# First units of an attention and feed-forward kernel: the first mask bias on GpSimd, four low halves of keys left out, side work given out anew

## The chip, the cores and the metric

The kernel runs on the 8 cores of one Trainium2 chip. Every core works on 1024 rows of one batch (two cores share a batch of 2048) with its own copy of all weights, and the cores exchange nothing. The metric is the device time of the slowest core in microseconds (us).

## What is computed

Cross attention with 16 heads of 32 columns over 154 keys, then a feed-forward block whose two layers each have a mixture of three LoRA experts. The reference, cut to what matters:

```python
x = x + _L0_xattn_ref(_layernorm(x), ctx_1024, ctx_1024, mask, Wq, Wk, Wv, Wo)
x = x + _L0_ffn_ref(_layernorm(x), W1, b1, A1, B1, R1, W2, b2, A2, B2, R2)

# attention                                    # feed-forward layer ("mole")
q = einsum('bsd,hdk->bhsk', queries, Wq)       gates = softmax(einsum('bsd,de->bse', x, Rw))
attn = einsum('bhsk,bhtk->bhst', q, k)         z = einsum('bsd,edr->ebsr', x, A)
attn = attn / sqrt(32)                         zg = z * gates
attn = where(mask == 0, -inf, attn)            return x @ W + b + einsum('ebsr,erh->bsh', zg, Bm) / 8
p = softmax(attn); o = einsum('bhst,bhtk->bhsk', p, v); out = o @ Wo.T
```

x is (4, 2048, 512), the context (4, 154, 512), the hidden layer 2048 wide, all in float32.

## The kernel before

**Split products.** Float32 operands are split into a high half, rounded to the format that TensorE multiplies in one pass (fp32r), and a low half, the rest. A product is then three passes: high x high, high x low and low x high. ScalarE makes nearly all high halves (`copy`), VectorE the low halves (`less`, the whole minus the high half), and GpSimd a part of those whose operands lie in SBUF. This is the side work that tables at the head of the kernel give out.

**Units.** A core's rows are two tiles of 512 rows, a tile four blocks of 128 rows, and the heads are four groups of four. A unit is one block with one group: 32 units, the first tile's being 0 to 15. For unit u TensorE makes the scores (`score`, L573, 4 matmuls in two pairs), VectorE adds the mask's bias, scales and takes the top (`read_scores`, L1478), ScalarE takes the exponentials (`exps`, L1123), VectorE inverts the sums (L1487), GpSimd normalises (`normalise`, L1872 and L1874), and three units later TensorE transposes the probabilities (L583, L586), of which ScalarE and VectorE make the halves pT.

**Stages.** In the units' gaps TensorE takes stages from the table PLAN: M (column means of Wq, L638, which centre the weights so that the layer norm's mean need not be taken off), K (keys of a group), Q (queries of a tile and group, whole or in halves 0 and 1), V (values), PV (probabilities times values), Y (output projection), X (transposed normalised rows). What a stage made in unit u is taken by ScalarE and VectorE in unit u + 1. Other tables say in which unit ScalarE (PREPARE_HI), VectorE (PREPARE_LO) and GpSimd (POOL, POWERS) do side work: halves of weights (wq, wk, wv, wo, wf), of the LoRA parts (ar; b1s and b2s from b), of xT (the next tile), row statistics (stats, ln), the reciprocal roots (rstd, L1803). Each engine works its list strictly in order, so an instruction that waits holds up all behind it.

**The start.** SyncE issues the loads in a fixed order: wq0, ctx, wk0, four pieces of xT, a row block, the mask of the first tile (L492), then the other weights. TensorE first runs warming matmuls on a constant (`warm`, L907), whose numbers are in WARM: before M0, after M0, after K0 and after Q(0,0); WARM_IN can put some behind the scores of a unit. Then come K0 and Q(0,0). ScalarE and VectorE write the keys of group 0 straight into place: each head has two copies, one for the half of the contraction with q's high half and one for the half with q's low half. That makes 8 high halves (L1019) and 8 low halves (L1322) of 32x154. `key0_lo` releases the first pair of score matmuls, `lo["K"]` the second. Then VectorE takes the statistics of the first row block, the two low halves of qT, and turns the first tile's mask into a bias (L1406). The keys of groups 1 to 3 go through k_parts and are placed by DMA and GpSimd: SyncE waits for K1's low half (L503), issues 4 placings, the second tile's mask and b_raw (L509).

**After the units** comes the tail, and the feed-forward block: six blocks of Strassen products with matmuls of 512 and 270 columns, which the change does not touch.

Of the kernel before, what the change touches and what calls it, by code (L numbers as in the profile page):

```python
# [17 lines left out]
ALU = mybir.AluOpType  # L18
# [12 lines left out]
HG = P // DK  # L31
# [24 lines left out]
WHOLE = 2  # L56
# [17 lines left out]
BEFORE = [("M", 0), ("K", 0), ("Q", 0, 0, WHOLE)]  # L74
PLAN = {
    0: [("M", 1), ("K", 1), ("K", 2)],
    1: [("M", 2)],
    2: [("Q", 0, 1, WHOLE)],
    3: [("K", 3)],
    4: [("Q", 0, 2, WHOLE)],  # L80
    6: [("V", 0), ("V", 1)],
    7: [("Q", 0, 3, 0), ("Q", 0, 3, 1)],
    9: [("PV", 0, 0, WHOLE)],
    11: [("PV", 0, 1, 0)],
    12: [("PV", 0, 1, 1)],
    13: [("Q", 1, 0, 0)],
    14: [("Q", 1, 0, 1)],
    15: [("Q", 1, 1, 0), ("PV", 0, 2, 0)],
    16: [("PV", 0, 2, 1)],
    18: [("Q", 1, 1, 1)],  # L90
    19: [("Q", 1, 2, 0), ("PV", 0, 3, WHOLE)],
# [16 lines left out]


PREPARE_HI = {  # L110
    0: [("wq", 1), ("wk", 3)],
    1: [("wq", 2), ("wv", 0), ("wv", 1), ("wv", 2)],
    3: [("wv", 3), ("wq", 3), ("lora", 0)],
    4: [("lora", 1)],
    5: [("lora", 2)],
    8: [("lora", 3)],
    9: [("xT", 1, 0)],
    10: [("xT", 1, 1), ("xT", 1, 2)],
    12: [("xT", 1, 3)],
    13: [("wo", 0)],  # L120
    14: [("wo", 1)],
    15: [("wo", 2)],
    18: [("wo", 3)],
    29: [("wf", 0)],
# [1 line left out]
}  # L126

PREPARE_LO = {
    0: [("centre", 1), ("stats", 0, 1), ("wq", 1), ("stats", 0, 2)],
    1: [("centre", 2), ("stats", 0, 3), ("wq", 2)],  # L130
    2: [("centre", 3)],
    5: [("wq", 3), ("lora", 0)],
    9: [("mask", 1)],
    10: [("xT", 1, 0)],
    11: [("xT", 1, 1)],
    12: [("stats", 1, 0)],
    13: [("stats", 1, 1)],
    15: [("stats", 1, 2)],
    18: [("stats", 1, 3)],
    22: [("ln", 0, "stats")],  # L140
    23: [("ln", 1, "stats")],
    24: [("ln", 0, "norm")],
    25: [("ln", 2, "stats")],
    26: [("ln", 1, "norm"), ("ln", 3, "stats")],
    28: [("ln", 2, "norm")],
    29: [("ln", 3, "norm")],
}

POWERS = {
    0: [("stats", 0, 1), ("stats", 0, 2)],  # L150
    1: [("stats", 0, 3), ("wk", 3)],
    13: [("stats", 1, 0), ("stats", 1, 1)],
    15: [("stats", 1, 2)],
    17: [("stats", 1, 3)],
}
POOL = {
    0: [("key1",)],
    1: [("wv", 0), ("wv", 1)],
    2: [("wv", 2)],
    3: [("wv", 3)],  # L160
    5: [("lora", 1)],
    6: [("lora", 2)],
    7: [("lora", 3)],
    10: [("xT", 1, 2)],
    11: [("xT", 1, 3)],
    14: [("wo", 0)],
    15: [("wo", 1)],
    16: [("wo", 2)],
    19: [("wo", 3)],
    20: [("y", 0)],  # L170
    21: [("ln", 0)],
    22: [("y", 1), ("ln", 1)],
    23: [("y", 2), ("y", 3)],
    26: [("ln", 2)],
    27: [("ln", 3)],
    29: [("wf", 0)],
    31: [("wf", 1)],
}
# [47 lines left out]
def build(nc, xT, x, ctx, mask, Wq, Wk, Wv, Wo, Wf, AR12, Bb, out):  # L226
    with ExitStack() as stack:
# [12 lines left out]
        stats = mem.place("stats", [P, 6], F32)  # L240
# [11 lines left out]
        ar = mem.place("ar", [P, C + 2, ARW], F32R)  # L252
# [21 lines left out]
        wq = mem.place("wq", [P, G, 2, C, P], F32R)  # L274
# [10 lines left out]
        wo = mem.place("wo", [P, 2, C, D], F32R)  # L285
# [187 lines left out]
        def key_blocks(g):  # L473


            for h in range(HG):
                for half in range(2):
                    first = half * HALF + h % 2 * DK
                    yield (keys[first:first + DK, g, h // 2, :, h % 2 * KEYS:(h % 2 + 1) * KEYS],
                           slice(h * DK, (h + 1) * DK))  # L480

        with nc.Block() as block:
# [836 lines left out]
            def _(dve):  # L1319
# [89 lines left out]
                def take(a):  # L1409
# [593 lines left out]
```

## Time and profile before

| | before |
|---|---|
| median of three runs | 358.46 us (357.94 to 374.68) |
| profiled execution, its own time | 358.25 us |
| its span on the slowest core (core 6) | 356.4 us |
| spans of all cores | 352.5 to 356.4 us |
| TensorE (PE) busy, share of the span | 337.5 us, 95% |
| VectorE (DVE) | 268.2 us, 75% |
| ScalarE (ACT) | 178.7 us, 50% |
| GpSimd (POOL) | 126.3 us, 35% |
| chain that ended last, by engine | PE 72%, DVE 10%, ACT 6%, DMA 5%, issue 3%, POOL 2% |

Busy time counts from an instruction's start to its end; matmuls are pipelined, so the busy time of TensorE shows that it had work, not that it ran at its peak. The chain that ended last is followed back from the last instruction, at each step to what released it. In a row on a stretch, each busy time is followed by the number of instructions in brackets, and behind the clock stand the DMA engines' busy share and GB/s. The clock (PEclk) is the one granted to TensorE as a share of 2.4 GHz. One run of the three, 374.68 us, had a lower clock on one die and is left out of comparisons.

### The profile page before, as it was taken

The numbers are of one execution on the slowest core, as the hardware profiler recorded it, in microseconds if no ns is written. First come the engines' busy times: TensorE is split into PE (matmuls) and PEld (weight loads), VectorE is DVE, ScalarE is ACT, GpSimd is POOL, SyncE is SP. The second block draws the span as 40 slices with busy tenths as digits, with TensorE's granted clock in tenths as the row PEclk, the third lists the DMA queues.
The fourth block names the chain that finished last, engine by engine and source line by source line (L and its number), as shares of the span: only waits on it lengthen the run. The fifth ranks groups of instructions, "written<-read, shape, count | busy, mean of one in ns | idle before, by whom it ended". The sixth has DMA issues, their size and how long they took to land.

```text
span 356.4 us, 5970 instructions; the slowest of 8 cores (352.5 to 356.4 us)
## 1 busy us (share of the span) xinstructions
PE 337.5 (95%) x1931; PEld 293.0 (82%) x1931; DVE 268.2 (75%) x713; ACT 178.7 (50%) x501; POOL 126.3 (35%) x160
## 2 busy tenths in 40 slices
PE   7679998999999999999889999999999999999996
PEld 7567886778888777888558899899898999999874
DVE  3789699998979995489579769296593874946746
ACT  1768899999978898226443142032330323212120
POOL 9147958777665665146500400300302003000000
PEclk9889999999999999999999999999999999999999
DMA  7961808300003011106000100303003011020006
GB/s 149 305 238 38 196 6 241 115 2 0 1 3 123 1 53 66 59 1 185 2 0 11 51 0 0 123 0 111 13 2 121 2 60 62 2 66 0 0 2 235
DMA packets 14703, 23.56 MB, mean 66 GB/s; under 512 B 3568, under 2 KB 5872, under 8 KB 14192
## 3 DMA queue, kind: packets, MB, share of 16 engines
q1 hardware_dynamic: 14672, 23.17, 21.9%
q8 instruction: 16, 0.26, 0.3%
q14 instruction: 15, 0.12, 0.1%
HBM read 20.28 MB, written 2.10 MB: 63 GB/s over the span
## 4 chain that ended last, share of the span: by engine, by line
PE 72%; DVE 10%; ACT 6%; DMA 5%; issue 3%; POOL 2%; SPq 1%; DVEq 0%; POOLq 0%; ACTq 0%
PE banks L893 22%; PE banks L731 22%; PE banks L660 15%; PE banks L888 3%; DMA b_raw<-Bb 3%; DVE probs L1478 3%; ACT probs L1123 2%; PE banks L573 2%; PE banks L753 2%; DMA ctx_raw<-ctx 2%; PE banks L583 2%; PE banks L703 1%; DVE xrow L1656 1%; DVE pT L1322 1%; SPq L506 1%
## 5 line engine op out<-in xcount | busy, mean ns | idle before, releaser
L893 PEld LDWEIGHTS banks<-w2s,hid 128*128 128x128 f32 x576 | 76.3, 189 | 2.6
L893 PE MATMUL banks<-w2s,hid 128*128 128x270 f32 x576 | 77.5, 289 | 0.0
L1918 POOL TENSOR_TENSOR w_raw<-w_raw 128x256 f32<-128x256 f32 x28 | 22.0, 786 | 119.3 <-DMA w_raw<-Wf 117.6
L1656 DVE TENSOR_TENSOR xrow<-banks,xrow 128x540 f32<-128x540 f32 (+1 forms) x64 | 45.0, 710 | 19.0 <-PE banks L893 18.5
L1216 ACT ACTIVATE hid<-hid_raw 128x512 fp32r<-128x512 f32 x32 | 20.1, 632 | 75.8 <-DVE hid_raw L1538 75.8
L1123 ACT ACTIVATE probs<-probs,neg_top 128x154 f32<-128x154 f32 x128 | 52.6, 419 | 3.0 <-DVE neg_top L1478 2.9
L731 PE MATMUL banks<-xops,w1s 128*128 128x512 f32 x210 | 52.6, 392 | 0.0
L731 PEld LDWEIGHTS banks<-xops,w1s 128*128 128x128 f32 x210 | 38.7, 188 | 7.2
L1478 DVE CUSTOM_DVE_ANT_0 probs<-banks,bias,rstd 128x154 f32<-128x154 f32 x128 | 40.6, 373 | 3.5 <-PE banks L573 2.1
L1538 DVE TENSOR_TENSOR hid_raw<-banks,sum 128x512 f32<-128x512 f32 x32 | 21.8, 684 | 27.3 <-PE banks L753 27.1
L1872 POOL TENSOR_TENSOR normed<-probs,inv_total 128x512 f32<-128x512 f32 x32 | 33.5, 1046 | 22.8 <-DVE inv_total L1487 22.5
L573 PE MATMUL banks<-keys,qT 128*128 128x308 f32 x128 | 27.3, 322 | 5.3 <-DVE qT L1322 2.6
L573 PEld LDWEIGHTS banks<-keys,qT 128*128 128x128 f32 x128 | 20.3, 188 | 12.1 <-DVE neg_top L1478 6.4
L1019 ACT ACTIVATE sum<-banks 128x512 f32<-128x512 f32 x9 | 5.4, 597 | 43.1 <-PE banks L731 43.1
L660 PE MATMUL banks<-xnT,wq 128*128 128x512 f32 x96 | 25.1, 405 | 0.0
L1123 ACT ACTIVATION_READ_ACCUMULATOR probs<-probs,neg_top 128x1 f32 x128 | 25.1, 196 | 0.0
L660 PE MATMUL banks<-pT,vals 128*128 128x512 f32 x96 | 24.5, 399 | 0.5 <-DVE pT L1322 0.5
L1322 DVE TENSOR_TENSOR pT<-banks,pT 128x512 fp32r<-128x512 f32 x32 | 21.9, 683 | 3.2 <-ACT pT L1019 2.9
L1592 DVE SCALAR_TENSOR_TENSOR hid<-hid_raw,hid 128x512 fp32r<-128x512 f32 x32 | 21.9, 700 | 2.3 <-ACT hid L1216 1.4
L660 PE MATMUL banks<-wo,oT 128*128 128x512 f32 x96 | 23.3, 395 | 0.0
L731 PE MATMUL banks<-xnT,w1s 128*128 128x512 f32 x84 | 21.9, 396 | 0.5 <-DVE xrow L1656 0.5
L660 PEld LDWEIGHTS banks<-pT,vals 128*128 128x128 f32 x96 | 17.4, 188 | 4.3 <-DVE pT L1322 0.9
(150 smaller groups left out, 611.9 us busy)
## 6 DMA issues: line engine op xcount, KB each, us to landing
w_raw<-Wf SPq DMA_DIRECT2D x16, 512.0 KB, 4.2
out<-xrow SPq DMA_DIRECT2D x8, 256.0 KB, 2.2
wq_raw<-Wq SPq DMA_DIRECT2D x4, 256.0 KB, 11.4
wk_raw<-Wk SPq DMA_DIRECT2D x4, 256.0 KB, 10.7
xT_raw<-xT SPq DMA_DIRECT2D x4, 256.0 KB, 8.4
xrow<-x SPq DMA_DIRECT2D x4, 256.0 KB, 11.4
wv_raw<-Wv SPq DMA_DIRECT2D x1, 1024.0 KB, 15.1
xT_raw<-xT SPq DMA_DIRECT2D x1, 1024.0 KB, 7.3
```

Of the source, the lines that this page charges most:

```text
L573: last = pe.matmul(score_bank[p][:, 0:PAIR], qT[:, g % 2, p, s * P:(s + 1) * P], keys[:, g, p, j, :], start=(j == HI), stop=(j == LO))
L660: last = pe.matmul(place[:, 0:cols], *pairs[n], start=(n == 0), stop=(n == len(pairs) - 1))
L731: last = pe.matmul(place[:, :], weights(i, c), moving(k, c), start=(start and n == 0), stop=(read and n == 5))
L893: done = pe.matmul(y_place(p, t, s)[:, half, 0:DZ // 2], rows, w2(p, i, b)[:, cols], start=(i == 0 and m == 0), stop=(i == 1 and m == 2))
L1123: last = nc.scalar.activation(own, own, ACT.Exp, bias=neg_top[:, u % DEPTH, h:h + 1], scale=-1.0, accum_out=total[:, u % DEPTH, h:h + 1])
L1322: return nc.vector.tensor_tensor(place, whole, raw(high), ALU.subtract)
L1478: last = nc.vector.tensor_tensor_reduce(out=probs[:, u % DEPTH, h, :], in0=score_bank[h // 2][:, cols], in1=bias[:, t, s, :], scale=rstd[: ...
L1538: nc.vector.tensor_tensor(place[:, :], psum[:, :], other[:, :], ALU.add).then_inc(done, 1)
L1592: nc.vector.scalar_tensor_tensor(out=hid(p, block)[:, LO, :], in0=whole(p, block), scalar=0.0, in1=raw(hid(p, block)[:, HI, :]), op0=ALU.m ...
L1656: nc.vector.tensor_tensor(rows, psum, rows, ALU.add).then_inc(y2_added, 1)
L1872: nc.gpsimd.tensor_tensor(own[:, 0:HG * P].rearrange("p (h k) -> p h k", h=HG), probs[:, u % DEPTH, :, 0:P], inv.to_broadcast([P, HG, P]), ...
L1918: nc.gpsimd.tensor_tensor(own[:, to, :], own[:, one, :], own[:, two_, :], op).then_inc(w1_sums, 1)
```

## The change

1. `take(("K", 0))` on VectorE makes four of the eight low halves of group 0: for each head only that of the copy which meets q's high half. The product of the low halves of q and k, so far added for this group, is left out there, as it is in the other products; its place keeps the zeros of the first memset. `key0_lo` is released after two low halves instead of four, `lo["K"]` after four instead of eight.
2. The first tile's bias is made on GpSimd, behind its memsets and ahead of the first rstd, and no longer on VectorE behind Q(0,0).
3. WARM goes from 6, 11, 0, 0 to 4, 3, 0, 2, and WARM_IN puts 2 behind the scores of unit 0.
4. Stages and side work are given out anew: K3 and Q(0,1) one unit earlier, V(0) in unit 5 instead of 6, X(0,1) in unit 27 instead of 28; the statistics of unit 0 ahead of centring; wk3's low half ahead of unit 0's normalising; ar's and wq3's low halves from VectorE to GpSimd; both halves of b1s in unit 4 on ScalarE and after unit 6 on GpSimd. In units 6, 14, 20 and 29 the halves of pT come ahead of what the stages left, and in unit 4 the exponentials come first.

```diff
@@ tables @@
 PLAN = {
     0: [("M", 1), ("K", 1), ("K", 2)],
-    1: [("M", 2)],
-    2: [("Q", 0, 1, WHOLE)],
-    3: [("K", 3)],
+    1: [("M", 2), ("Q", 0, 1, WHOLE)],
+    2: [("K", 3)],
     4: [("Q", 0, 2, WHOLE)],
-    6: [("V", 0), ("V", 1)],
-    7: [("Q", 0, 3, 0), ("Q", 0, 3, 1)],
+    5: [("V", 0)],
+    6: [("V", 1)],
+    7: [("Q", 0, 3, WHOLE)],
...
-WARM = [6, 11, 0, 0]
-WARM_IN = {}
-HALVES_FIRST = []
-EXPS_FIRST = []
+WARM = [4, 3, 0, 2]
+WARM_IN = {0: 2}
+HALVES_FIRST = [6, 14, 20, 29]
+EXPS_FIRST = [4]
@@ vector engine, take @@
-                            for nth, (place, rows) in enumerate(key_blocks(0)):
-                                dve.wait_ge(key0_hi, nth // 2 * 2 + 2)
+                            blocks = list(key_blocks(0))
+                            for h in range(HG):
+
+                                place, rows = blocks[2 * h + h // 2]
+                                dve.wait_ge(key0_hi, 2 * h + 2)
                                 last = less(place[:, LO, :], psum[rows, 0:KEYS], place[:, HI, :])
-                                if nth == HG - 1:
+                                if h == 1:
                                     last.then_inc(key0_lo, 1)
@@ vector engine, program @@
                 take(("Q", 0, 0, WHOLE))
-                prepare(("mask", 0))
@@ gpsimd, program @@
                 nc.gpsimd.memset(raw(ar[:, :, :]), 0.0).then_inc(zeros, 1)
+                pool.wait_ge(loaded["mask0"], 16)
+                nc.gpsimd.tensor_scalar(bias[:, 0, :, :], mask_in[:, 0, :, :], 0, MASKED,
+                                        ALU.is_equal, ALU.mult).then_inc(bias_ready, 1)
                 power(0, 0, 1)
```

TensorE's order from the first instruction to the scores of unit 3, before (L907 is a warming matmul, L638 a stage M, L660 a product of K or Q, L573 the scores of a unit):

```order
L907 MATMUL banks<-mean_of 128x128 x6
L638 MATMUL banks<-wq_raw,mean_of 128x128 x4
L907 MATMUL banks<-mean_of 128x128 x11
L660 MATMUL banks<-ctxT,wk 128x256 x12
L660 MATMUL banks<-xnT,wq 128x512 x12
L573 MATMUL banks<-keys,qT 128x308 x4
L638 MATMUL banks<-wq_raw,mean_of 128x128 x4
L660 MATMUL banks<-ctxT,wk 128x256 x24
L573 MATMUL banks<-keys,qT 128x308 x4
L638 MATMUL banks<-wq_raw,mean_of 128x256 x4
L573 MATMUL banks<-keys,qT 128x308 x4
L660 MATMUL banks<-xnT,wq 128x512 x12
```

The same stretch of the change, where the line numbers are three lower:

```order
L904 MATMUL banks<-mean_of 128x128 x4
L635 MATMUL banks<-wq_raw,mean_of 128x128 x4
L904 MATMUL banks<-mean_of 128x128 x3
L657 MATMUL banks<-ctxT,wk 128x256 x12
L657 MATMUL banks<-xnT,wq 128x512 x12
L904 MATMUL banks<-mean_of 128x128 x2
L570 MATMUL banks<-keys,qT 128x308 x4
L904 MATMUL banks<-mean_of 128x128 x2
L635 MATMUL banks<-wq_raw,mean_of 128x128 x4
L657 MATMUL banks<-ctxT,wk 128x256 x24
L570 MATMUL banks<-keys,qT 128x308 x4
L635 MATMUL banks<-wq_raw,mean_of 128x256 x4
```

There are two warming matmuls on either side of unit 0's scores; behind the last row shown, Q(0,1) now comes ahead of unit 2's scores.

VectorE's order between xnT's halves and the reading of unit 0, before:

```order
L1322 TENSOR_TENSOR xnT<-xT_raw,xnT 128x512 x4
L1322 TENSOR_TENSOR keys<-banks,keys 32x154 x8
L1379 BN_STATS stats<-xrow_68 128x6
L1381 BN_AGGR moments<-stats 128x2
L1366 TENSOR_SCALAR var_eps<-moments 128x1
L1322 TENSOR_TENSOR qT<-banks,qT 64x512 x2
L1406 TENSOR_SCALAR bias<-mask_in 128x616
L1478 ISA probs,neg_top<-banks,bias,rstd 128x154
```

The same stretch of the change:

```order
L1319 TENSOR_TENSOR xnT<-xT_raw,xnT 128x512 x4
L1319 TENSOR_TENSOR keys<-banks,keys 32x154 x4
L1376 BN_STATS stats<-xrow_68 128x6
L1378 BN_AGGR moments<-stats 128x2
L1363 TENSOR_SCALAR var_eps<-moments 128x1
L1319 TENSOR_TENSOR qT<-banks,qT 64x512 x2
L1478 ISA probs,neg_top<-banks,bias,rstd 128x154
```

Four low halves and the bias are gone; the bias stands on GpSimd ahead of the first rstd.

ScalarE's order around unit 4 (b1s are the two copies of b, probs the exponentials of a unit), before:

```order
L1019 ACTIVATE pT<-banks 128x4x128
L1123 ACTIVATE probs,total<-probs,neg_top 128x154 x4
L1019 ACTIVATE b1s<-b_raw 96x1024
L1019 ACTIVATE qT<-banks 64x512 x2
L1019 ACTIVATE pT<-banks 128x4x128
L1123 ACTIVATE probs,total<-probs,neg_top 128x154 x4
L1019 ACTIVATE b1s<-b_raw 96x1024
```

The same stretch of the change:

```order
L1120 ACTIVATE probs,total<-probs,neg_top 128x154 x4
L1016 ACTIVATE pT<-banks 128x4x128
L1016 ACTIVATE b1s<-b_raw 96x1024 x2
L1016 ACTIVATE qT<-banks 64x512 x2
L1016 ACTIVATE pT<-banks 128x4x128
L1120 ACTIVATE probs,total<-probs,neg_top 128x154 x4
```

Both copies of b now stand ahead of the high halves of Q(0,2) (qT).

## Rows read from the trace of the kernel before

**Rows 1.** Spans and mean granted clock of three of the eight cores.

```profile
core 0: 352.5 us, clock 0.995
core 2: 354.5 us, clock 0.998
core 6: 356.4 us, clock 0.990
```

**Rows 2.** Core 6 in stretches: length, busy PE, PEld, DVE, ACT, POOL, then PEclk.

```profile
12.00:26.40 14.40, 11.82 (x59) 10.71 (x60) 12.97 (x35) 8.93 (x26) 3.68 (x5) 0.78 0.84 254
44.00:84.00 40.00, 37.56 (x201) 30.73 (x200) 38.55 (x155) 39.06 (x140) 28.93 (x37) 1.00 0.27 82
84.00:119.00 35.00, 35.00 (x192) 30.39 (x191) 31.01 (x117) 29.92 (x104) 23.20 (x30) 1.00 0.10 32
119.00:131.00 12.00, 11.05 (x71) 9.28 (x69) 11.66 (x49) 11.51 (x39) 6.74 (x11) 1.00 0.00 1
```

**Rows 3.** Timeline of TensorE, core 6: start, us, what, [idle before <- releaser].

```profile
5.33 2.62 PE L907 MATMUL banks<-mean_of 128*128 128x128 f32 x22
...
11.97 2.90 PE L660 MATMUL banks<-ctxT,wk 128*128 128x256 f32 x12 [4.03 <-DVE wk L1322]
14.67 3.12 PE L660 MATMUL banks<-xnT,wq 128*128 128x512 f32 x12
20.17 0.52 PE L573 MATMUL banks<-keys,qT 128*128 128x308 f32 x2 [2.38 <-DVE qT L1322]
20.89 0.53 PE L573 MATMUL banks<-keys,qT 128*128 128x308 f32 x2 [0.20 <-DVE qT L1322]
...
26.53 0.73 PE L573 MATMUL banks<-keys,qT 128*128 128x308 f32 x4
```

**Rows 4.** The same timeline on core 0 (first row) and core 2.

```profile
23.68 0.73 PE L573 MATMUL banks<-keys,qT 128*128 128x308 f32 x4
...
19.60 0.52 PE L573 MATMUL banks<-keys,qT 128*128 128x308 f32 x2 [2.55 <-DVE qT L1322]
20.32 0.52 PE L573 MATMUL banks<-keys,qT 128*128 128x308 f32 x2 [0.21 <-DVE qT L1322]
...
24.86 0.73 PE L573 MATMUL banks<-keys,qT 128*128 128x308 f32 x4
```

**Rows 5.** Timeline of VectorE and ScalarE at the start, core 6.

```profile
12.35 2.49 DVE L1322 TENSOR_TENSOR xnT<-xT_raw,xnT 128x512 fp32r<-128x512 f32 x4
15.55 2.63 DVE L1322 TENSOR_TENSOR keys<-banks,keys 32x154 fp32r<-32x154 f32 x8 [0.71 <-ACT keys L1019]
...
19.34 1.41 DVE L1322 TENSOR_TENSOR qT<-banks,qT 64x512 fp32r<-64x512 f32 x2
20.78 0.75 DVE L1406 TENSOR_SCALAR bias<-mask_in 128x616 bf16<-128x616 int32 x1
...
14.91 2.49 ACT L1019 ACTIVATE keys<-banks 32x154 fp32r<-32x154 f32 x8 [1.83 <-PE banks L660]
```

**Rows 6.** Core 6: GpSimd's first rstd; the mask's load, its issue and time to landing.

```profile
19.39 0.56 POOL L1803 TENSOR_TENSOR rstd<-var_eps,minus_half 128x1 f32<-128x1 f32 x1 [9.29 <-DVE var_eps L1366]
...
5.33 0.75 SPq L492 DMA_DIRECT2D mask_in<-mask  x1
...
DMA to landing us min/median/max: 8.5/8.5/8.5
```

**Rows 7.** Core 6: ScalarE's first copy of b, and its wait.

```profile
42.26 1.06 ACT L1019 ACTIVATE b1s<-b_raw 96x1024 fp32r<-96x1024 f32 x1 [1.50 <-DMA b_raw<-Bb]
```

**Rows 8.** Timeline of VectorE and GpSimd, core 6, from 65.7 to 68.2 us.

```profile
65.78 0.89 DVE L1322 TENSOR_TENSOR xnT<-xT_raw,xnT 128x512 fp32r<-128x512 f32 x1
...
66.08 0.81 POOL L1874 TENSOR_TENSOR normed<-probs,inv_total 128x104 f32<-128x104 f32 x1
66.85 1.30 POOL L1831 TENSOR_TENSOR xnT<-xT_raw,xnT 128x512 fp32r<-128x512 f32 x1
```

**Rows 9.** TensorE's waits from 26 to 131 us, core 6: total, times, longest.

```profile
PE banks L573 <- DVE neg_top L1478: 2.2, 5, 1.0
```

More of the change, by code:

```diff
@@ L87 @@
     14: [("Q", 1, 0, 1)],
-    15: [("Q", 1, 1, 0), ("PV", 0, 2, 0)],
+    15: [("PV", 0, 2, 0), ("Q", 1, 1, 0)],
     16: [("PV", 0, 2, 1)],
@@ L95 @@
     23: [("Y", 0, 2, WHOLE)],
-    24: [("Q", 1, 3, 0), ("Q", 1, 3, 1)],
+    24: [("Q", 1, 3, WHOLE)],
     25: [("Y", 0, 3, WHOLE)],
-    26: [("PV", 1, 0, 0), ("PV", 1, 0, 1)],
-    27: [("X", 0, 0)],
-    28: [("X", 0, 1)],
+    26: [("PV", 1, 0, WHOLE)],
+    27: [("X", 0, 0), ("X", 0, 1)],
     29: [("PV", 1, 1, WHOLE)],
@@ L110 @@
 PREPARE_HI = {
[L111 to L115, printed above, removed]
+    0: [("wk", 3), ("wq", 1)],
+    1: [("wq", 2), ("wv", 0), ("wv", 1)],
+    2: [("lora", 0), ("wv", 2)],
+    3: [("wv", 3), ("wq", 3)],
+    4: [("lora", 1), ("lora", 2)],
     8: [("lora", 3)],
     9: [("xT", 1, 0)],
[L118 to L121, printed above, removed]
+    10: [("xT", 1, 1)],
+    11: [("xT", 1, 2), ("xT", 1, 3)],
+    14: [("wo", 0), ("wo", 1)],
     15: [("wo", 2)],
@@ L128 @@
 PREPARE_LO = {
-    0: [("centre", 1), ("stats", 0, 1), ("wq", 1), ("stats", 0, 2)],
+    0: [("stats", 0, 1), ("stats", 0, 2), ("centre", 1), ("wq", 1)],
     1: [("centre", 2), ("stats", 0, 3), ("wq", 2)],
     2: [("centre", 3)],
-    5: [("wq", 3), ("lora", 0)],
     9: [("mask", 1)],
@@ L136 @@
     12: [("stats", 1, 0)],
-    13: [("stats", 1, 1)],
+    14: [("stats", 1, 1)],
     15: [("stats", 1, 2)],
@@ L140 @@
     22: [("ln", 0, "stats")],
[L141 to L145, printed above, removed]
+    23: [("ln", 0, "norm")],
+    24: [("ln", 1, "stats")],
+    25: [("ln", 1, "norm")],
+    26: [("ln", 2, "stats"), ("ln", 3, "stats")],
+    27: [("ln", 2, "norm")],
     29: [("ln", 3, "norm")],
@@ L149 @@
 POWERS = {
[L150 to L154, printed above, removed]
+    0: [("stats", 0, 1), ("stats", 0, 2), ("wk", 3)],
+    1: [("stats", 0, 3)],
+    15: [("stats", 1, 0), ("stats", 1, 1)],
+    16: [("stats", 1, 2)],
+    18: [("stats", 1, 3)],
 }
@@ L157 @@
     0: [("key1",)],
[L158 to L162, printed above, removed]
+    1: [("wv", 0)],
+    2: [("wv", 1)],
+    3: [("wv", 2), ("wv", 3)],
+    4: [("ar",), ("wq", 3)],
+    6: [("lora", 1), ("lora", 2)],
     7: [("lora", 3)],
@@ L165 @@
     11: [("xT", 1, 3)],
-    14: [("wo", 0)],
-    15: [("wo", 1)],
-    16: [("wo", 2)],
+    13: [("wo", 0)],
+    16: [("wo", 1), ("wo", 2)],
     19: [("wo", 3)],
     20: [("y", 0)],
[L171 to L174, printed above, removed]
+    21: [("ln", 0), ("y", 1)],
+    22: [("ln", 1)],
+    23: [("y", 2)],
+    24: [("y", 3)],
+    25: [("ln", 2)],
     27: [("ln", 3)],
```

## The prediction

> **What bounds the kernel now.** I read four views. First the spans of all cores [rows 1]: the time is that of the slowest core, and core 6 with 356.4 us is 1.9 us behind core 2. The profiled run took 358.25 us, so 1.85 us lie outside the span. The sum below is made against 358.25; the median of the three runs is 358.46, 0.2 above it, and the forecast is given for the median.
>
> Second, where TensorE waits on core 6 [rows 2]. From 84 to 119 us it is busy in all 35.00 us, and in the next twelve it lacks 0.95 us. The change alters no instruction of TensorE behind the start, so time can be won only where it still waits: at the start, between 26 and 84 us, and around 120 us.
>
> Third the start, core by core [rows 3, 4]. The scores of unit 1 start at 26.53 us on core 6, at 23.68 on core 0 and at 24.86 on core 2. Subtracted from the spans [rows 1] that leaves 329.9, 328.8 and 329.6 us. What comes behind unit 1 takes nearly the same time on each, and the slowest core is the one that starts last. An edit at the start is worth what it moves unit 1 on that core.
>
> Fourth the clock there: 0.78 between 12 and 26.4 us, 1.00 afterwards [rows 2]. K0, the first product of the keys, took 2.90 us for 12 matmuls of 256 columns, nearly as long as Q0 behind it for 12 of 512 (3.12) [rows 3]: K0 ran at the lower of the two levels, 1.2 GHz, Q0 mostly at 2.4. TensorE had waited 4.03 us just before K0, and 2.38 before the first scores.
>
> **The change part by part.** *Four low halves less.* VectorE makes eight in 2.63 us, 15.55 to 18.18 [rows 5]. Halving that would give 1.3 us, but ScalarE's eight high halves end only at 14.91 + 2.49 = 17.40 [rows 5], and each pair of them releases one low half, so the last low half (0.31 us) runs from 17.41 to 17.72. The gain is 0.46 us. Behind it stand the row statistics and qT's two low halves (from 19.34), which move up with it, and the scores.
>
> *The mask.* Its 0.75 us leave VectorE [rows 5], so reading unit 0 can start 1.2 us sooner. TensorE does not wait for that reading: between its second half of unit 0 (20.89) and unit 1 (26.53) it is at work on M1, K1 and K2 [rows 3]. The mask's value for the end is 0, which stays so until VectorE comes to unit 1 after TensorE has its scores. On GpSimd the pass stands where that engine waited 9.29 us for the first variance, until 19.39 [rows 6]. Its trace shows no such operation. From below, VectorE's own 0.75; from above, GpSimd's two-input pass over 512 elements took 1.30 [rows 8], which for 616 is 1.6. I take 1.6, since GpSimd's passes are the nearer rows. The mask was issued at 5.33 and landed 8.5 us later [rows 6], at 13.8, so the pass is over by 15.4: 4.0 us of cover. Beyond that each us delays wk1 and wk2, and K1 behind them, one for one.
>
> *Warming matmuls.* Six and eleven at the start become four and three. The eleven are 22 passes in 2.62 us, 0.24 us each pair [rows 3]. They ended at 7.95, long before K0, so taking eight away frees nothing on core 6. It lengthens the wait before K0 from 4.0 to 5.9 us. K0 is at the lower level already, but the clock may rise later in Q0. If all of Q0 ran at that level it would take twice K0's 2.90, 5.8 us, and end at 20.5 instead of 17.79. I take +0.8 us, less than a third of that, since only the wait grows. qT's first low half needs Q0's end and a copy of 0.6 us: 17.79 + 0.8 + 0.05 + 0.6 = 19.24, where it could have come at 18.88, so +0.4; bounds 0 and +2.3. Two new warms behind Q0 lie in TensorE's wait and cost nothing. Two more behind unit 0 stand before M1 on the path: +0.48 at the full level, 1.0 at the lower.
>
> *What the shorter wait gives.* TensorE's wait before unit 0 falls from 2.38 to about 1 us. Core 2 waited 2.55 us and kept its clock: from its second half of unit 0 to unit 1 it took 24.86 - 20.32 = 4.54 us, core 6 took 26.53 - 20.89 = 5.64 [rows 3, 4]. I expect the full level, -1.1; bounds -1.1 and 0.
>
> *K3, Q(0,1) and V earlier, the side work.* Unit 1 releases K1's low half, SyncE's placing of keys and, behind that, the load of b. ScalarE waits for b until 42.26, 1.50 us idle [rows 7]. What TensorE gains in units 1 to 4 by the new order ends in this wait, which moves only with unit 1. In the new order Q(0,1) stands ahead of unit 2's scores, so VectorE reads unit 3 about 2 us and unit 4 about 0.7 us later than now. The 1.50 us cover that; above them, each us counts. From b's landing to 84 us ScalarE is the tight engine, busy for 39.1 of 40 us from 44 to 84 [rows 2]. It now makes two copies of b at once, but has the same set of work in all. VectorE loses wq3 and ar (1.0 us), which is what it then waits longer for qT's high half behind the second copy. GpSimd gets both passes on b1s in a row and normalises unit 7 about 1.4 us later, just before it is needed. I take -0.1 for all of this, between -1.5 and +0.7.
>
> *Around 120 us* TensorE lacks 0.95 us of 12, while VectorE is busy for 11.66 and ScalarE for 11.51 [rows 2]. Their work stays the same when X and the norms move up by a unit. I take 0, at best -0.4.
>
> **Sum:** -0.46 + 0.4 + 0.48 - 1.1 - 0.1 = -0.8 us, so 357.45 against 358.25, and about 357.6 against the median.
>
> **A rule against it.** VectorE's low half of xnT took 0.89 us beside a GpSimd pass, which itself took 0.81 for only 104 elements [rows 8]; the first four, with GpSimd idle, took 2.49 us together [rows 5], 0.62 from one to the next, 0.7 at most for one. That is 0.2 us for each that GpSimd runs beside. The mask on GpSimd would run from 13.8 on, beside the last two of those first four (12.35 to 14.84), which lead to the first scores: 2 x 0.2 = 0.4 us. On core 6 VectorE waited 0.71 us behind them for ScalarE [rows 5], which hides it. The Trainium skill's page "GPSIMD Engine Reference", section "8. Key points", says that GpSimd shares its SBUF interfaces with VectorE and that they contend where VectorE's instruction has two SBUF inputs. By that rule, with nothing to hide it, the sum would be -0.4; the trace agrees with the rule itself.
>
> **Rivals.** (1) *The low clock lasts through Q0, and the kernel is slower.* For: eight warms fewer, a longer wait before K0. Against: core 2 had the full clock after waiting 2.55 us. Q0 then ends at 20.5 and qT's low half comes at 21.15 instead of 19.34: +1.8 + 0.48 - 1.1 = +1.2, 359.6. It decides from a Q0 end of 19.4 us on. (2) *The second low stretch stays*, and the change doesn't do what it says: -0.46 + 0.4 + 0.5 to 1.0 = +0.4 to +0.9, 359.1. For: core 6 lost its clock after 2.38 us of waiting, less than core 2 had. (3) *The side work gives more*: TensorE waits for neg_top five times between 26 and 131 us, 2.2 us in all [rows 9]; with two thirds of that gone on top of the forecast, 356.1. Against: ScalarE and VectorE are nearly full in the same stretches [rows 2]. (4) *The shared port costs its 0.4*, 358.0.
>
> **How the numbers follow.** Chances: forecast 0.40, (1) 0.17, (2) 0.18, (3) 0.20, (4) 0.05. The likeliest is 357.6, its own range 356.9 to 358.2. The range 355.9 to 359.7 takes in the rivals and leaves out the far ends of (1) and (3). A measurement of this kernel can tell about 2%, 7.2 us, from no change, and no case reaches that. Faster 0.01, same 0.97, slower 0.02, the last for a mask pass on GpSimd of over 10 us.
>
> **What would show it.** Right: the last low half of the keys follows ScalarE's last high half; unit 1 starts by 26.2 us on the slowest core, at a clock of 1.00 from the first scores to K2; span minus start of unit 1 stays at 329 to 330; ScalarE still waits for b. Wrong: Q0 ending beyond 19.4 us, a mask pass that ends after 19 us, or a span minus unit 1 below 328.5 or above 330.5.

## The result, and the profile after

| | before | after |
|---|---|---|
| median of twelve runs | 358.41 us | 359.64 us |
| ratio to before, 95% interval | 1 | 1.0032 (1.0021 to 1.0043) |
| profiled execution, its own time | 358.25 us | 360.18 us |
| its span on the slowest core (core 6) | 356.4 us | 358.4 us |
| TensorE busy, share of the span | 337.5 us, 95% | 338.4 us, 94% |
| VectorE; ScalarE; GpSimd busy | 268.2; 178.7; 126.3 us | 266.2; 179.8; 130.0 us |

The kernel became slower by 0.3%, about 1.2 us: less than the 2% that separates faster from slower here, but beyond the measurement's uncertainty, and on the other side of the forecast's 0.8 us gain. Of each kernel one execution in twelve had a lower clock on one die (374.68 and 395.36 us), and the ratios, intervals and mean spans in this document leave such executions out.

The spans of the same cores as in [rows 1]:

```profile
core 0: 354.4 us, clock 1.000
core 2: 354.6 us, clock 1.000
core 6: 358.4 us, clock 0.990
```

TensorE on core 6, the timeline that answers to [rows 3]:

```profile
10.91 2.90 PE L657 MATMUL banks<-ctxT,wk 128*128 128x256 f32 x12 [1.93 <-DVE wk L1319]
14.29 3.34 PE L657 MATMUL banks<-xnT,wq 128*128 128x512 f32 x12 [0.48 <-DVE xnT L1319]
17.47 0.61 PE L904 MATMUL banks<-mean_of 128*128 128x128 f32 x4
20.21 0.53 PE L570 MATMUL banks<-keys,qT 128*128 128x308 f32 x2 [2.14 <-DVE qT L1319]
20.94 0.52 PE L570 MATMUL banks<-keys,qT 128*128 128x308 f32 x2 [0.20 <-DVE qT L1319]
...
23.26 3.96 PE L657 MATMUL banks<-ctxT,wk 128*128 128x256 f32 x24
27.06 0.73 PE L570 MATMUL banks<-keys,qT 128*128 128x308 f32 x4
```

The scores of unit 1 start at 27.06 us, 0.5 later than before. Averaged over the eight cores the start is even (24.65 us, 24.71 before, from these timelines). The loss is behind it: span minus start of unit 1 is 331.3 us on core 6 against 329.9, and over the cores 331.1 against 329.2. VectorE and GpSimd at the start, core 6, against [rows 5, 6]:

```profile
16.11 0.30 DVE L1319 TENSOR_TENSOR keys<-banks,keys 32x154 fp32r<-32x154 f32 x1
16.63 0.31 DVE L1319 TENSOR_TENSOR keys<-banks,keys 32x154 fp32r<-32x154 f32 x1 [0.22 <-ACT keys L1016]
17.26 0.32 DVE L1319 TENSOR_TENSOR keys<-banks,keys 32x154 fp32r<-32x154 f32 x1 [0.32 <-ACT keys L1016]
17.90 0.32 DVE L1319 TENSOR_TENSOR keys<-banks,keys 32x154 fp32r<-32x154 f32 x1 [0.32 <-ACT keys L1016]
...
21.01 0.38 DVE L1478 CUSTOM_DVE_ANT_0 probs<-banks,bias,rstd 128x154 f32<-128x154 f32 x1 [0.22 <-POOL rstd L1802]
```

```profile
18.04 2.29 POOL L1891 TENSOR_SCALAR bias<-mask_in 128x616 bf16<-128x616 int32 x1 [7.93 <-DMA mask_in<-mask]
20.30 0.57 POOL L1802 TENSOR_TENSOR rstd<-var_eps,minus_half 128x1 f32<-128x1 f32 x1
```

The four low halves run one behind each pair of ScalarE's high halves. The mask's pass takes 2.29 us and starts only when the mask has landed, at 18.04; the first rstd comes behind it at 20.30, and VectorE waits 0.22 us for it. The same core in stretches, as in [rows 2]:

```profile
12.00:26.40 14.40, 11.59 (x60) 10.35 (x60) 10.39 (x29) 10.21 (x27) 7.33 (x7) 0.88 0.94 310
84.00:119.00 35.00, 34.62 (x187) 29.46 (x186) 30.87 (x123) 30.21 (x105) 24.96 (x33) 1.00 0.10 32
119.00:131.00 12.00, 10.75 (x68) 9.41 (x67) 11.36 (x46) 10.71 (x39) 5.52 (x9) 1.00 0.00 1
```

TensorE, full from 84 to 119 us before, now lacks 0.38 us there. And where ScalarE waited 1.50 us for b [rows 7], it waits 0.20:

```profile
42.09 2.01 ACT L1016 ACTIVATE b1s<-b_raw 96x1024 fp32r<-96x1024 f32 x2 [0.20 <-DMA b_raw<-Bb]
```

**Loss 1, units 2 to 5.** TensorE on core 1 of the changed kernel:

```profile
32.32 0.73 PE L570 MATMUL banks<-keys,qT 128*128 128x308 f32 x4
32.90 0.60 PE L580 MATMUL banks<-ident,normed 128*128 128x128 f32 x4
33.33 0.27 PE L583 MATMUL banks<-ident,normed 128*128 128x128 f32 x1
35.20 1.12 PE L570 MATMUL banks<-keys,qT 128*128 128x308 f32 x4 [1.60 <-DVE neg_top L1478]
36.16 0.60 PE L580 MATMUL banks<-ident,normed 128*128 128x128 f32 x4
36.60 0.27 PE L583 MATMUL banks<-ident,normed 128*128 128x128 f32 x1
36.63 4.59 PE L657 MATMUL banks<-xnT,wq 128*128 128x512 f32 x12
41.06 0.74 PE L570 MATMUL banks<-keys,qT 128*128 128x308 f32 x4
```

K3 has gone to unit 2, so only short transposes stand between unit 3 (32.32) and unit 4, whose scores wait 1.60 us for VectorE to read unit 3. Before, on the same core, K3 filled that place, with a wait of 0.47 us ahead of it:

```profile
32.42 1.67 PE L660 MATMUL banks<-ctxT,wk 128*128 128x256 f32 x12 [0.47 <-POOL wk L1811]
33.93 0.86 PE L573 MATMUL banks<-keys,qT 128*128 128x308 f32 x4
```

VectorE is late because Q(0,1)'s low halves and the centring of wq3 come ahead of that reading:

```profile
32.33 1.41 DVE L1319 TENSOR_TENSOR qT<-banks,qT 64x512 fp32r<-64x512 f32 x2
33.77 0.69 DVE L1330 TENSOR_TENSOR wq_raw<-banks,wq_raw 128x512 f32<-128x512 f32 x1
34.38 0.37 DVE L1478 CUSTOM_DVE_ANT_0 probs<-banks,bias,rstd 128x154 f32<-128x154 f32 x1
```

Behind the wait Q(0,2) takes 4.59 us. Core 0 had the same wait (1.59) and took 3.05 for it. The stretch from 36 to 41 us shows why, core 0 first, then core 1:

```profile
36.00:41.00 5.00, 5.00 (x29) 4.28 (x28) 2.75 (x17) 5.00 (x15) 5.00 (x7) 1.00 0.59 129
36.00:41.00 5.00, 5.00 (x19) 4.12 (x19) 2.52 (x11) 4.04 (x16) 5.00 (x7) 0.66 1.01 190
```

The granted clock is 1.00 on core 0 and 0.66 on core 1: two thirds of these 5 us went by at the lower level, 1.2 GHz. Cores 5, 6 and 7 lost it too, 4 of 8. Between these two cores the difference stays to the end: span minus start of unit 1 is 331.9 us on core 1 (356.6 - 24.70) and 330.3 on core 0 (354.4 - 24.11). It is not the only loss there. Core 3 kept its clock and has 332.3 us: ahead of Q(0,1) its TensorE waited 1.35 us for VectorE's low halves of the keys, where five other cores waited 0.3.

**Loss 2, unit 20, on all eight cores.** GpSimd on core 0:

```profile
85.06 1.05 POOL L1871 TENSOR_TENSOR normed<-probs,inv_total 128x512 f32<-128x512 f32 x1
86.07 0.36 POOL L1873 TENSOR_TENSOR normed<-probs,inv_total 128x104 f32<-128x104 f32 x1
86.39 0.55 POOL L1802 TENSOR_TENSOR rstd<-var_eps,minus_half 128x1 f32<-128x1 f32 x1
```

The second tile's last rstd is in POWERS[18] and no longer in POWERS[17]: it now stands behind a normalising pass. VectorE waits for it, 1.33 us where the same core waited 0.87 before, and unit 20's second pair of scores waits for VectorE:

```profile
87.17 0.38 DVE L1478 CUSTOM_DVE_ANT_0 probs<-banks,bias,rstd 128x154 f32<-128x154 f32 x1 [1.33 <-POOL rstd L1802]
```

```profile
89.41 0.46 PE L570 MATMUL banks<-keys,qT 128*128 128x308 f32 x2
90.04 0.55 PE L570 MATMUL banks<-keys,qT 128*128 128x308 f32 x2 [0.17 <-DVE qT L1319]
...
92.37 0.72 PE L570 MATMUL banks<-keys,qT 128*128 128x308 f32 x4
```

From unit 20 to unit 21 it is 92.37 - 89.41 = 2.96 us. Before, it was 90.42 - 87.88 = 2.54, with no gap in unit 20's scores. VectorE, then TensorE, core 0 before:

```profile
85.22 0.38 DVE L1478 CUSTOM_DVE_ANT_0 probs<-banks,bias,rstd 128x154 f32<-128x154 f32 x1 [0.87 <-POOL rstd L1803]
```

```profile
87.88 0.77 PE L573 MATMUL banks<-keys,qT 128*128 128x308 f32 x4
...
90.42 0.72 PE L573 MATMUL banks<-keys,qT 128*128 128x308 f32 x4
```

### The profile page after: what moved, and what is told of

The parts are those of the page before. It is cut to its first block, busy times and chain, and to the rows that moved or that the text cites. A ratio compares the mean times of both kernels' runs of the same rounds, so it can differ in the third digit from the quotient of the medians.

```text
span 358.4 us, 5943 instructions; the slowest of 8 cores (353.3 to 358.4 us)
## 1 busy us (share of the span) xinstructions
PE 338.4 (94%) x1919; PEld 293.7 (82%) x1919; DVE 266.2 (74%) x706; ACT 179.8 (50%) x501; POOL 130.0 (36%) x163
## 4 chain that ended last, share of the span: by engine, by line
PE 76%; DVE 12%; POOL 4%; DMA 3%; issue 3%; ACT 1%; SPq 1%; DVEq 0%; POOLq 0%
PE banks L890 22%; PE banks L728 21%; PE banks L657 17%; DVE probs L1478 4%; PE banks L885 3%; PE banks L570 3%; DMA xT_raw<-xT 3%; PE banks L750 2%; PE banks L580 2%; DVE qT L1319 2%; POOL normed L1871 1%; PE banks L700 1%; DVE pT L1319 1%; POOL wo L1862 1%; DVE xrow L1656 1%
## 5 line engine op out<-in xcount | busy, mean ns | idle before, releaser
L1871 POOL TENSOR_TENSOR normed<-probs,inv_total 128x512 f32<-128x512 f32 x32 | 33.4, 1043 | 25.2 <-DVE inv_total L1487 25.1
L657 PE MATMUL banks<-xnT,wq 128*128 128x512 f32 x96 | 26.9, 427 | 0.5 <-DVE xnT L1319 0.5
L1120 ACT ACTIVATION_READ_ACCUMULATOR probs<-probs,neg_top 128x1 f32 x128 | 25.1, 196 | 0.0
L657 PEld LDWEIGHTS banks<-xnT,wq 128*128 128x128 f32 x96 | 18.7, 203 | 4.8 <-issue 0.7
```

Source lines behind the costliest of these rows:

```text
L657: last = pe.matmul(place[:, 0:cols], *pairs[n], start=(n == 0), stop=(n == len(pairs) - 1))
L1120: last = nc.scalar.activation(own, own, ACT.Exp, bias=neg_top[:, u % DEPTH, h:h + 1], scale=-1.0, accum_out=total[:, u % DEPTH, h:h + 1])
L1871: nc.gpsimd.tensor_tensor(own[:, 0:HG * P].rearrange("p (h k) -> p h k", h=HG), probs[:, u % DEPTH, :, 0:P], inv.to_broadcast([P, HG, P]), ...
```

## The experiments

The kernels ran in three groups. Each ratio is to the kernel before, run in turns on the same chip; the intervals are 95%. "Mean span" is the mean of the eight cores' spans, minus that of before. It is steadier than the time of the slowest core (its standard error is 0.1 to 0.2 us). "Changed" is the kernel after the change, whose own mean span is 356.1 us. It was measured ahead of the three groups, so a comparison with it is less sharp than one with before.

**First group: which part loses?** Before 358.36 us.

*q01_back.* Q(0,1) in unit 2 and K3 in unit 3 again.

```diff
-    1: [("M", 2), ("Q", 0, 1, WHOLE)],
-    2: [("K", 3)],
+    1: [("M", 2)],
+    2: [("Q", 0, 1, WHOLE)],
+    3: [("K", 3)],
```

> The change with Q(0,1) put back into unit 2 and K3 into unit 3, all else as in the change. In the changed kernel's trace unit 4's scores start 10.0 to 12.1 us behind unit 1's, where before it was 9.3 (10.3 on core 2), and on cores 1, 5, 6 and 7 the step from unit 4 to unit 5 takes 5.85 us instead of 4.3, at a clock of 0.6. Theory A (the new order of units 1 to 4 costs the time): unit 4 comes at 9.3 again, no core's step from 4 to 5 exceeds 4.3, span minus start of unit 1 falls from 331.1 on average to about 329.8, and the time falls by 1.2 to 2.5 us, to about 357.5. Theory B (the start with fewer warming matmuls costs it): nothing changes behind unit 1, time 359 to 360. Theory C (side work moved to GpSimd costs it): unit 4 comes early but unit 9 stays where it is, time 359 to 360.

358.73 us, ratio 1.0012 (0.9996 to 1.0028), mean span +0.4. Its timelines have unit 4 between 9.5 and 10.6 us behind unit 1, not at the expected 9.3, and unit 5 4.26 us behind unit 4 on all eight cores, with the clock at 1.00. TensorE on core 1, where K3 again stands ahead of unit 4:

```profile
31.26 1.68 PE L658 MATMUL banks<-ctxT,wk 128*128 128x256 f32 x12
33.74 1.08 PE L571 MATMUL banks<-keys,qT 128*128 128x308 f32 x4 [0.81 <-DVE qT L1320]
...
35.13 3.04 PE L658 MATMUL banks<-xnT,wq 128*128 128x512 f32 x12
```

So the new places of Q(0,1) and K3 cost 0.7 (by the ratios) to 0.9 us (by the medians) of the 1.2. From unit 20 to 21 it is still 2.98 us: a second loss.

*no_halves20.* `HALVES_FIRST = [6, 14, 29]`.

> The change without unit 20 among the units where the halves of pT go ahead of what the stages left. Behind unit 20 every core of the changed kernel needs 38.2 us to unit 31, before it was 37.7, and the step from 20 to 21 is 2.97 us instead of 2.5. If that entry is the cause: 37.7 again, time lower by 0.5 us than the change's (359.1). If it is the norms or X moved up by a unit: no change in that step.

359.34 us, 1.0021 (1.0000 to 1.0042), mean span +1.4. Unit 20 to 21 still takes 2.98 us. The order of pT's halves isn't the cause.

*warm_back.* `WARM = [6, 11, 0, 2]`, the two behind unit 0 kept.

> The change with 6 and 11 warming matmuls around the first stage M instead of 4 and 3; the two behind Q(0,0) and the two behind unit 0 stay. Theory B: K0 takes 1.7 us instead of 2.9 on most cores, unit 1 starts 0.5 to 1 us sooner, time lower by that, 358.7 to 359.2. Theory A: the start may gain a little, but the 1.9 us behind unit 1 stay, so the time stays within 0.5 us of the change's. It can also lose where the first load of Wq lands late, since the eleven then delay K0.

359.49 us, 1.0022 (1.0006 to 1.0038), mean span +1.0 (355.8 against the changed kernel's 356.1, each with 0.1 of error). The warms do act: K0 takes 1.67 us on six of the eight cores, where in the changed kernel it took 2.90 on six. But unit 1 starts at 24.58 us in the mean of the cores (24.65), and the time shows no gain that is clear of noise.

*keys_mask_only.* The kernel before with the four low halves and the mask on GpSimd, its tables untouched.

> The kernel before with only two parts of the change: four low halves of the first keys instead of eight, and the first bias on GpSimd. Tables and warming as before. My prediction's steps give -0.5 us for the keys and 0 for the mask, 357.9 against 358.4. Rival: GpSimd's pass takes 2.3 us in the changed kernel's trace (1.6 was taken) and on core 6 starts at 18.0, when the mask has landed, so the first rstd is late and reading unit 0 waits 0.2 us for it; if that and the later low halves of wk1 and wk2 count, the time is 358.4 to 358.9. Theory A: no loss of over 0.2 us behind unit 1.

357.94 us, 0.9988 (0.9971 to 1.0005), mean span -0.4. That is the size predicted for the two, but its interval takes in no change.

**Second group: what in Q(0,1) and K3, and what at unit 20?** Before 358.42 us.

*k3_in_unit3.* K3 alone goes back to unit 3; Q(0,1) stays in unit 1.

```diff
-    2: [("K", 3)],
+    3: [("K", 3)],
```

> The kernel after the change with one thing altered: the keys' last piece K3 stands in unit 3 again (where before had it), so that TensorE has about 2.3 us of matmuls to do between the scores of unit 3 and those of unit 4, while the order on VectorE (the low halves of Q(0,1) in unit 1, ahead of the reading of unit 3) stays the changed one. Theory A1 (the loss in units 1 to 5 is mainly the granted clock, which falls at 36 to 41 us on four of the eight cores because TensorE stands idle about 1.85 us before the scores of unit 4): no wait of that length before unit 4, no lower clock between 36 and 41 us on any core, unit 5 follows unit 4 by 4.3 us everywhere (5.85 on cores 1, 5, 6 and 7 of the changed kernel), and the time falls by 0.6 to 1.0 us to about 358.8. Rival A2 (the loss is the lateness of the keys and of unit 4 itself, which comes from VectorE's order): unit 4 still starts 10.0 to 10.5 us behind unit 1, and the time stays at 359.3 to 359.6.

358.55 us, 1.0007 (0.9994 to 1.0021), mean span +0.6. TensorE and the stretch, core 1:

```profile
32.68 1.67 PE L657 MATMUL banks<-ctxT,wk 128*128 128x256 f32 x12
34.76 1.12 PE L570 MATMUL banks<-keys,qT 128*128 128x308 f32 x4 [0.41 <-DVE neg_top L1478]
...
36.18 3.05 PE L657 MATMUL banks<-xnT,wq 128*128 128x512 f32 x12
```

```profile
36.00:41.00 5.00, 5.00 (x29) 4.31 (x28) 2.66 (x14) 4.56 (x16) 5.00 (x7) 1.00 0.67 132
```

K3 fills the wait; 0.41 us are left of 1.60 before unit 4 (0.61 stand before unit 3 instead), the clock is 1.00 on all eight cores, and unit 5 follows unit 4 by 4.31 us everywhere. Unit 4 itself is as late as in the changed kernel (10.3 us behind unit 1 here, 10.5 there). The mean span is 355.3 us against the changed kernel's 356.1. So the loss goes with TensorE's wait and the clock behind it (A1), and not with the lateness of unit 4 (A2). In the four kernels of this study that have the 1.6 us wait (the changed one, no_halves20, warm_back, power_at_17) the clock fell on 14 of 32 profiled cores; in the other ten kernels, whose longest wait between units 3 and 4 is 0.98 us, on none of 80.

*keys_only.* The kernel before with the four low halves alone.

> The kernel before with one part of the change alone: of the first keys' low halves only the four that are used later are computed; the mask of the first tile stays on VectorE. The prediction's term: -0.46 us, so about 357.9. Rival (the four halves left out were covered by ScalarE's high halves, and what the two parts together gained came from the mask's move): no change, 358.3 to 358.4.

358.31 us, 1.0001 (0.9987 to 1.0015), mean span +0.2, against the prediction of -0.46, although the trace shows the mechanism: on core 6 ScalarE's high halves run from 14.70 for 2.48 us, and the last low half starts at 17.22.

*power_at_17.* The last rstd of the second tile in unit 17 again.

```diff
 POWERS
-    18: [("stats", 1, 3)],
+    17: [("stats", 1, 3)],
```

> The kernel after the change with one entry put back: the reciprocal root of the second tile's fourth row block goes to GpSimd in unit 17 as before, not in unit 18, that is ahead of two normalizing passes (1.05 and 0.36 us) and not behind them. Theory C (the 0.5 us that the changed kernel loses on all eight cores between the starts of units 20 and 21 comes from VectorE's wait for this value at 85.8 to 87.2 us on core 0, 1.33 us against 0.87 before): the wait falls to about 0.9, unit 20 to 21 takes 2.5 instead of 2.98 us, unit 20 to 31 takes 37.7 instead of 38.2, and the time falls by 0.4 to 0.5 us to about 359.1. Rival (it comes from the order of the second tile's queries and statistics, or from the output weights that now lie together in unit 16): 2.98 stays, and the time stays at 359.5.

359.19 us, 1.0033 (1.0016 to 1.0050). The median fell by 0.45 us as expected, the ratio did not, and the mean span fell by 0.6 against the changed kernel's (356.1, 355.5). The trace is plain. GpSimd, then VectorE, then TensorE, all on core 0:

```profile
86.66 0.55 POOL L1802 TENSOR_TENSOR rstd<-var_eps,minus_half 128x1 f32<-128x1 f32 x1 [0.81 <-DVE var_eps L1363]
```

```profile
87.45 0.38 DVE L1478 CUSTOM_DVE_ANT_0 probs<-banks,bias,rstd 128x154 f32<-128x154 f32 x1 [0.87 <-POOL rstd L1802]
```

```profile
90.16 0.73 PE L570 MATMUL banks<-keys,qT 128*128 128x308 f32 x4
...
92.67 0.74 PE L570 MATMUL banks<-keys,qT 128*128 128x308 f32 x4
```

GpSimd now waits for the variance instead of being late with the root, VectorE's wait falls from 1.33 to 0.87 us, and unit 20 to 21 is 2.51 us, on all cores. Why the ratio doesn't show it isn't settled by this run. The lower clock at 36 to 41 us stood on six of its eight profiled cores and on four of the changed kernel; that this hides the root's gain is likely, but not shown. both_back and k3_and_power_back, below, have the root without it.

The same run limits what the clock costs. Cores 4 and 7 kept the clock, and yet their spans minus unit 1 are 331.7 and 332.1 us, no shorter than the 331.1 to 332.2 of the six others. Their ScalarE waited 1.19 and 1.83 us for b, and TensorE then stood ahead of unit 8, on core 7 for 1.28 us:

```profile
54.83 1.16 PE L570 MATMUL banks<-keys,qT 128*128 128x308 f32 x4 [1.28 <-DVE neg_top L1478]
```

On five of the six cores that lost the clock, ScalarE waited for b not at all, and on core 3 for 0.62 us. So where b lands late, the clock's 1.5 us and the wait for b overlap. In the changed kernel, no_halves20 and warm_back together, the cores that lost the clock have 331.7 us behind unit 1 in the mean, the others 331.0.

*both_back.* q01_back and power_at_17 together.

> The kernel after the change with both suspected causes of loss put back: Q(0,1) in unit 2 and K3 in unit 3, and the reciprocal root in unit 17. If theories A and C hold and their amounts add up (-0.9 and -0.45 from 359.64), 358.3, which is the time of the kernel before to within 0.2 us. If the loss is elsewhere, 358.7 (the time with the first alone) or more.

358.03 us, 0.9999 (0.9984 to 1.0013), mean span 0.0. With both put back the loss is gone, within the interval. Against q01_back the root alone gives 0.13% (mean span -0.4).

**Third group: the start, and a faster kernel.** Before 357.79 us, 0.6 less than in the second group, so the expectations' times, which start from that group, are to be compared by their differences from before.

*k3_and_power_back.* K3 in unit 3 and the root in unit 17, Q(0,1) still in unit 1.

> The kernel after the change with K3 in unit 3 and the reciprocal root in unit 17, Q(0,1) still in unit 1. The run with K3 alone came to 358.55 and the root was worth 0.45: if the two are apart in place and add up, 358.1 (0.3 below the kernel before). If the lateness of unit 4 that stays (about 10.5 us behind unit 1 against 9.3 before) costs something of its own, 358.4 or more.

357.70 us, 0.9997 (0.9984 to 1.0011), mean span 0.0. Two entries of the tables put back bring the kernel to the time of before. The expected 0.3 us below before did not come. Against k3_in_unit3 the root gives 0.10% (mean span -0.5). That is the third pair in which the mean span falls by 0.4 to 0.6; the ratios of the two pairs with an unchanged clock give 0.10 and 0.13%, with overlapping intervals.

*warms_as_before.* both_back with `WARM = [6, 11, 0, 0]` and `WARM_IN = {}`.

> The kernel both_back (Q(0,1) in unit 2, K3 in unit 3, the root in unit 17: 358.03) with the warming matmuls of before: six, eleven, none behind K0, none behind Q0, none in unit 0. The prediction's terms, turned round: the first keys and queries 0.4 us earlier or unchanged, unit 0 to unit 1 back from 5.3 to 6.4 us where the lower clock returns (+1.1), the warms behind Q0 and unit 0 gone (-0.48), together +0.2, 358.2. If the warms buy what the prediction said on the slowest core (0.6 net of their own time), 358.6. Rival, after the run that put the early warms back and changed little: the start comes out even, and the time stays at 358.0.

357.42 us, 1.0000 (0.9985 to 1.0014), mean span -0.2. The stretch from 20 to 26 us on core 0, of both_back, then of this kernel:

```profile
20.00:26.00 6.00, 5.89 (x43) 5.46 (x42) 4.77 (x15) 4.05 (x14) 3.62 (x4) 1.00 0.83 278
```

```profile
20.00:26.00 6.00, 6.00 (x32) 6.00 (x33) 4.90 (x16) 3.19 (x11) 3.66 (x5) 0.57 0.67 230
```

The warms do act on the clock: below 0.95 in this stretch are seven cores of eight without them, two with them (six before, two after the change). But the time doesn't change. That the warms behind unit 0, which stand on the path, take back what the clock gives is a likely account, not shown. Unit 1 starts at 24.2 us with the warms and 25.1 without, in the mean of the cores, but q01_back, with the same start as both_back, has 25.1 as well, so one profiled execution can't tell. And in both_back ScalarE then waited 1.0 to 1.5 us for b on four cores and TensorE 1.2 us ahead of unit 8 on the same four, against two cores with a wait for b without the warms.

*mask_only.* The kernel before with the mask's pass alone on GpSimd.

> The kernel before with the first tile's mask alone moved to GpSimd; all eight low halves stay. The prediction gave this 0 and the four halves -0.46; the run with the halves alone came to 358.31 (no change), the run with both to 357.94. If the prediction is right: 358.4. Rival: VectorE's mask pass of 0.75 us, which stands between the low halves and the first reading of scores, was on the path of the start, and 0.3 to 0.5 us go with it: 358.0.

357.45 us, 0.9997 (0.9985 to 1.0009), mean span -0.1: worth nothing, as predicted.

*keys_mask_warm.* keys_mask_only with `WARM = [6, 11, 0, 2]`: two warms behind Q0, none in unit 0.

> A candidate for a faster kernel: the kernel before with the four low halves, the mask on GpSimd, and two warming matmuls behind Q0, its tables of stages and side work untouched. The first two gave 357.94; the two warms cost 0.24 us (two of 0.12) and buy 1.1 us on the cores where the second stretch of lower clock goes: 357.4 if they act on the slowest cores, 358.1 if the lower clock stays there or the slowest cores never had it.

356.62 us, 0.9970 (0.9951 to 0.9989), mean span -0.8. It is the only kernel here that is faster than before beyond its interval, by 0.3%, and twice that against the changed one. It takes the change's low halves, its mask and the two warms behind Q0, and leaves its tables and its other warms. The two warms take 0.5 to 0.6 us of TensorE's wait (0.61 on core 0), not the 0.24 of the expectation, which counts each as one pass of 0.12 where it is two.

## Why the prediction was wrong

The predicted 357.6 us lay 0.8 below before. Measured are 359.64, at the upper end of the range (359.7). That this is still inside is luck: the range's upper part stood for a start that loses, and of core 6's 2.0 us more of span only 0.5 lie at the start (rival 2). The other 1.5 lie behind unit 1, where no rival had a loss.

**The step that failed** is the one on K3, Q(0,1), V and the side work: "What TensorE gains in units 1 to 4 by the new order ends in this wait", the 1.50 us of ScalarE for b, with the later readings of units 3 and 4 covered by it, and -0.1 for all. Measured behind unit 1 are +1.5 us on core 6 and +1.9 in the mean of the cores, beyond the bound of +0.7, and beyond the 330.5 us that the prediction gave as a mark of failure. The cover itself was there: from unit 5 to unit 9 core 6 takes 13.00 us for 14.56. But unit 5 starts 15.83 us behind unit 1 for 13.32, so the new order makes 2.5 us of lateness where 1.5 are covered. Three things were missed.

- It asked whose cover the lateness had, not what TensorE does meanwhile. With K3 moved ahead, TensorE has only transposes between units 3 and 4 and stands 1.60 us. The readings' order and their 2 us of lateness were named; the wait of TensorE they make was not. The cover was read on core 6 alone, too: before, the rows of b's first copy show no wait on cores 0, 3, 5 and 7; after, it is 0.20 us on core 6, 0.63 and 1.75 on cores 3 and 1, and none on the other five. Nor does b move only with unit 1: in the changed kernel it took from 7.6 to 11.0 us from issue to landing on cores 0 and 1.
- The clock was looked for only at the start. [Rows 3] had shown a loss of it after 2.38 us of waiting; here it fell after 1.60 us on about half of the cores, and Q(0,2) takes 4.59 for 3.05 us. k3_in_unit3 takes the wait away alone: 0.25% of the time back, no clock drop left.
- The root in POWERS[18] has no term of its own: it is one of the moves of the side work that were given one sum. It costs 0.4 to 0.5 us from unit 20 to 21 on every core. The prediction took TensorE as full from 84 to 119 us [rows 2] and looked for changes only where it waited. But nothing hides a new wait there: VectorE's grew by 0.46 us, the step by 0.42.

**The start, by its own terms.** *Four low halves, -0.46*: the pacing by ScalarE was right: the highs end at 15.38 + 2.49 = 17.87 and the last low starts at 17.90. The time can't settle it: alone +0.2, on top of the mask -0.3 (both mean spans, with 0.15 and 0.2 of error), and neither reaches -0.46. *The mask, 0*: right (mask_only). Its size and place were not: 2.29 us, not 1.6, and the mask landed at 18.04 on core 6, not 13.8: it was issued at 9.0 us, not 5.33, and took 8.9 to land. On the other cores it was issued between 5.0 and 6.6, took 7.8 to 10.3, and the pass started between 14.02 and 16.89. The pass ended at 20.33, later than the 19 us that the prediction gave as a mark of failure, and cost the 0.22 us of VectorE's wait, which TensorE does not see. The Trainium skill's page "GPSIMD Engine Reference", section "4.1 Engine selection", puts elementwise work with two inputs at about twice VectorE's time on GpSimd and calls one input roughly line-rate. This pass has one input and took 2.29 us for VectorE's 0.75 [rows 5], three times as long, so the measurement decides. *Fewer early warms, +0.4*: the time shows nothing (warm_back), the traces do. The prediction read core 6 alone, where K0 was at the lower level before. On five more cores K0 now takes 2.90 us for 1.67, and Q0 takes 3.65 us in the mean of the cores for 3.08. On core 6 Q0 took 3.34 us for 3.12 and ended at 17.63, before the 19.4 from which rival 1 decides. *The second low stretch, -1.1*: it goes on four of six cores, and on cores 1, 4 and 5 unit 0 to unit 1 then takes 0.9 to 1.1 us less, with the two new warms in it. But it stays on cores 6 and 7, and core 6 was the slowest. That is rival 2, on that core alone: unit 1 came 0.5 us later, within its +0.4 to +0.9. *The warms' own time, +0.48*: the two behind unit 0 start at 21.29 and M1 at 21.74, so 0.45, right. The start as a whole came out even, not at -0.7: in the mean of the cores unit 0 starts 0.4 us later, and unit 1 follows it 0.4 sooner.

**Rival 4** did not occur. The mask's pass met none of VectorE's four xnT passes on any core, as they were over before it began (on core 3 by 0.02 us). Beside it VectorE's later passes kept their length (0.32 us for a low half, 0.69 for the statistics). **Around 120 us** the 0 held: from unit 31 to the end the mean of the cores is 226.7 us against 226.9, and k3_and_power_back has the changed order there and no loss.

**What stays open.** How much of keys_mask_warm's gain is the warms' (mean span -0.4 against keys_mask_only, with 0.2 of error), and why the clock falls on one core after the 1.60 us and on its neighbour not. What the other moves of the tables cost is open as well: k3_and_power_back has the new start and still 0.27% more than keys_mask_warm (the intervals overlap). Its profiled execution shows where to look: unit 5 starts 14.7 us behind unit 1 in the mean of the cores, against 13.4 in keys_mask_warm and 13.5 in before, and 0.4 of that is back by unit 20. Also why the two warms pay there and all four do not pay in both_back; the pair behind unit 0, which stands on the path, is the likely difference, but it wasn't tried alone.

## What to carry to other kernels

When a stage is moved to an earlier unit, look at the unit that it leaves: an engine that had work between two dependent steps now stands, and here a wait of 1.6 us of TensorE cost up to 1.5 more in clock. When a sum is made for many small moves on an in-order engine, take each value that another engine waits for by itself, above all where the bounding engine is full. A change whose parts gain and lose is worth splitting: here three parts of the new start with the old tables gave 0.3%, and two entries of the new tables cost as much (1.0032 against 0.9997).

## What was not expected of the hardware

- In mid-kernel the granted clock fell behind a wait of 1.60 us of TensorE, on 14 of 32 cores with that wait and on none of 80 without it; with 0.41 us of wait at the same place, and 0.61 ahead of unit 3, k3_in_unit3 kept it on all eight.
- An integer mask of 128x616 turned into bf16 takes GpSimd 2.29 us on every core, VectorE 0.75 on seven cores of before and 1.34 on core 2.
- The mask's load landed at 14.0 us on one core and 18.0 on another of the same program: it was issued at 6.2 and 9.0, and took 7.8 and 8.9.
